# Rotating q and k with one fp32 matmul instead of two fp32r ones, and moving two GpSimd jobs, in a Perceiver block

## What was changed

The rotation takes the biased tile itself, in fp32, and the constant matrix in fp32, as one matmul; the high and low parts of the biased tile, their buffers, and the rounded copy of the constant matrix are gone. GpSimd adds b_o to the first three tiles of x ahead of its cosine products (the fourth stays behind cosine product 3), and its split of Wo waits until the last tile of q is split.

```diff
--- before.py
+++ after.py
@@ -189,9 +189,6 @@
         self.qb = [at(f"q_biased{s}", 82 + 2 * s, [P, N]) for s in range(2)]
         self.qc = [at(f"q_cos{s}", 86 + 2 * s, [P, N]) for s in range(2)]
         self.qs = [at(f"q_sin{s}", 90 + 2 * s, [P, N]) for s in range(2)]
-        self.qbh = [at(f"q_biased_hi{s}", 146 + 4 * s, [P, N], F32R) for s in range(2)]
-        self.qbl = [at(f"q_biased_lo{s}", 148 + 4 * s, [P, N], F32R) for s in range(2)]
-        self.rot = at("rotation", 94, [P, P], F32R)
         self.v = at("values", 186, [P, NT, (KV + 1) * HD])
         self.ap = [at(f"att_probs{s}", 191 + 4 * s, [P, 2, N]) for s in range(2)]
         self.apt = [at(f"att_probsT{s}", 199 + 4 * s, [P, 2, N]) for s in range(2)]
@@ -1031,7 +1028,6 @@
     o_turned, oT_hi, oT_lo, wo_done, xb, x2 = (sem(x) for x in (
         "out_turned", "outT_hi_made", "outT_lo_made", "wo_done", "x1_biased", "x2_made"))
     ln.summed_from(xb, wo_done, x2)
-    rot_made, biased_hi, biased_lo = sem("rotation_made"), sem("q_biased_hi_made"), sem("q_biased_lo_made")
     wo_loaded, wo_hi, wo_lo = sem("wo_loaded"), sem("wo_hi_made"), sem("wo_lo_made")
     PROJ_BANK, ROT_BANK, V_BANK = 2, 6, 4
     ps = m.ps
@@ -1076,20 +1072,19 @@
         @block.gpsimd
         def _(pool):
             zeros = m.const(C_ZERO).to_broadcast([P, D])
+            for t in range(NT - 1):
+                pool.wait_ge(s.ln1.h, t + 1)
+                pool.tensor_tensor(m.x[:, t, :], m.x[:, t, :], m.bo[:, :], ALU.add).then_inc(xb, 1)
             for j in range(len(tiles)):
-                pool.wait_ge(biased_hi, j + 1)
-                if j >= 2:
-                    pool.wait_ge(rotated, j - 1)
-                pool.tensor_tensor(m.qbl[j % 2][:, :], m.qb[j % 2][:, :], m.qbh[j % 2][:, :].bitcast(F32),
-                                   ALU.subtract).then_inc(biased_lo, 1)
+                pool.wait_ge(biased, j + 1)
                 if j >= 2:
                     pool.wait_ge(split_done, j - 1)
                 pool.tensor_tensor(m.qc[j % 2][:, :], m.qb[j % 2][:, :], m.const(C_COS, N), ALU.mult).then_inc(cosed, 1)
-                if j < NT:
-                    if j == NT - 1:
-                        pool.wait_ge(s.ln1.h, NT)
+                if j == NT - 1:
+                    pool.wait_ge(s.ln1.h, NT)
                     pool.tensor_tensor(m.x[:, j, :], m.x[:, j, :], m.bo[:, :], ALU.add).then_inc(xb, 1)
             pool.wait_ge(wo_loaded, 16)
+            pool.wait_ge(split_done, len(tiles))
             for c in range(QT):
                 pool.tensor_tensor(m.woh[:, c, :], m.wo[:, c, :], zeros, ALU.add).then_inc(wo_hi, 1)
             for c in range(QT):
@@ -1102,13 +1097,10 @@
         @block.tensor
         def _(pe):
             def rotate(j):
-                pe.wait_ge(biased_lo, j + 1)
+                pe.wait_ge(biased, j + 1)
                 if j >= 2:
                     pe.wait_ge(sined, j - 1)
-                else:
-                    pe.wait_ge(rot_made, 1)
-                pe.matmul(ps[:, ROT_BANK + j % 2, :], m.rot[:, :], m.qbh[j % 2][:, :], start=True, stop=False)
-                pe.matmul(ps[:, ROT_BANK + j % 2, :], m.rot[:, :], m.qbl[j % 2][:, :], start=False, stop=True).then_inc(rotated, 1)
+                pe.matmul(ps[:, ROT_BANK + j % 2, :], m.const(C_ROT, P), m.qb[j % 2][:, :], start=True, stop=True).then_inc(rotated, 1)
 
             def score(u):
                 t, first, n = units[u]
@@ -1117,7 +1109,7 @@
                 if u >= 2:
                     pe.wait_ge(exped, exps_through(u - 2))
                 elif u:
-                    pe.wait_ge(biased_hi, len(tiles))
+                    pe.wait_ge(biased, len(tiles))
                 for k in range(n):
                     i, col = head_place(u, k)
                     g, bank = (first + k) // (HEADS // KV), u % 2 * 2 + i
@@ -1143,7 +1135,7 @@
             pe.wait_ge(s.ln1.hTl, NT)
             for j in range(len(tiles)):
                 if j >= 2:
-                    pe.wait_ge(biased_hi, j - 1)
+                    pe.wait_ge(biased, j - 1)
                 project(j, slice(0 if j >= 2 else N // 2, N)).then_inc(projected, 1)
                 if j:
                     rotate(j - 1)
@@ -1241,8 +1233,6 @@
                 scale = 1.0 if kind == "k" else ATT_SCALE
                 act.activation(m.qb[j % 2][:, :], ps[:, PROJ_BANK + j % 2, :], ACT.Identity, bias=m.wT[:, col:col + 1],
                                scale=scale).then_inc(biased, 1)
-                act.activation(m.qbh[j % 2][:, :], ps[:, PROJ_BANK + j % 2, :], ACT.Identity, bias=m.wT[:, col:col + 1],
-                               scale=scale).then_inc(biased_hi, 1)
 
             def split_hi(j):
                 kind, c = tiles[j]
@@ -1261,7 +1251,6 @@
             s.ln1.scalar_keep(act, NT - 2)
             s.ln1.scalar_root(act, NT - 1)
             s.ln1.scalar_keep(act, NT - 1)
-            act.activation(m.rot[:, :], m.const(C_ROT, P), ACT.Copy).then_inc(rot_made, 1)
             act.activation(m.wT[:, R_BQ:R_BQ + QT], m.wT[:, R_BQ:R_BQ + QT], ACT.Copy, scale=ATT_SCALE).then_inc(bq_scaled, 1)
             fetch_function(act, m, ACT.Exp, 3)
             for j in range(len(tiles)):
```

## The computation

```python
def _rotary(t):
    ...
    x1, x2 = (t[..., :d // 2], t[..., d // 2:])
    t_rot = jnp.concatenate([-x2, x1], axis=-1)
    return t * cos + t_rot * sin
...
q = (x @ Wq + bq).reshape(b, s, NQ, D)
k = (x @ Wk + bk).reshape(b, s, NKV, D)
v = (x @ Wv + bv).reshape(b, s, NKV, D)
q = _rotary(q)
k = _rotary(k)
...
w = jax.nn.softmax(logits, axis=-1)
out = jnp.einsum('bhgqk,bkhd->bqhgd', w, v).reshape(b, s, NQ * D)
return out @ Wo + bo
```

## Where the time went without the edit

| | us |
|---|---|
| median of 3 runs (lowest to highest) | 824.1 (823.67 to 825.08) |
| the profiled execution, its own time | 824.37 |
| span of the profile | 822.6 |
| TensorE matmul busy (PE) | 767.6 (93%) |
| VectorE busy (DVE) | 516.0 (63%) |
| ScalarE busy (ACT) | 427.8 (52%) |
| GpSimd busy (POOL) | 339.5 (41%) |

### One profiled run, no edit

The page is one execution under the profiler, slowest core; times in us unless marked ns, Lnnn a source line. Parts: engine busy times, 40 slices in busy tenths (PEclk is TensorE's granted clock), DMA queues, the critical chain, the costliest instruction groups (busy, mean ns, idle before and its releaser), DMA issues. The chain is left out here.

```text
span 822.6 us, 10596 instructions
## 1 busy us (share of the span) xinstructions
PE 767.6 (93%) x3778; PEld 640.7 (78%) x3778; DVE 516.0 (63%) x727; ACT 427.8 (52%) x712; POOL 339.5 (41%) x260
## 2 busy tenths in 40 slices
PE   4999999999999999999978579999999979999994
PEld 3887888888888888877866479997788858888873
DVE  5324444544446445997749888754356549898983
ACT  4445554554555555774355556652213328787870
POOL 2466444475447542995236699525021000000002
PEclk9999999999999999999999869999999989999997
DMA  8552333222333212632020310020025359999963
GB/s 326 149 153 78 103 103 99 81 84 96 102 104 103 77 52 102 224 110 103 1 104 1 153 51 2 2 103 2 1 98 184 128 212 338 380 375 374 358 236 113
DMA packets 25684, 112.34 MB, mean 137 GB/s; under 512 B 3424, under 2 KB 4704, under 8 KB 18208
## 3 DMA queue, kind: packets, MB, share of 16 engines
q1 hardware_dynamic: 23888, 105.69, 36.8%
q0 software_dynamic: 1744, 5.98, 2.1%
HBM read 105.68 MB, written 6.03 MB: 136 GB/s over the span
## 5 line engine op out<-in xcount | busy, mean ns | idle before, releaser
L766 DVE TENSOR_TENSOR partial_max<-partial_max,banks 128x512 f32<-128x512 f32 x60 | 41.2, 687 | 147.4 <-PE banks L469 147.4
L694 POOL TENSOR_TENSOR ctxT_lo<-ctxT,ctxT_hi 128x512 fp32r<-128x512 f32 x64 | 82.8, 1295 | 90.0 <-ACT ctxT_hi L576 89.9
L1008 DVE TENSOR_TENSOR piece_lo<-piece,piece_hi 128x2048 fp32r<-128x2048 f32 x48 | 109.0, 2287 | 14.8 <-ACT piece_hi L998 14.5
L694 POOL TENSOR_TENSOR ctx_lo<-ctx,ctx_hi 128x512 fp32r<-128x512 f32 x64 | 84.4, 1319 | 74.7 <-ACT ctx_hi L580 74.5
L467 PE MATMUL banks<-g_hi,ctxT_hi 128*128 128x512 f32 x256 | 101.2, 395 | 3.5 <-DVE g_lo L849 2.5
L998 ACT ACTIVATE piece_hi<-piece 128x2048 fp32r<-128x2048 f32 x48 | 91.6, 1918 | 21.7 <-DMA piece<-in_pieces 21.3
L512 PE MATMUL banks<-probsT_hi,ctx_hi 128*128 128x512 f32 x256 | 100.8, 394 | 0.6 <-issue 0.4
L468 PE MATMUL banks<-g_hi,ctxT_lo 128*128 128x512 f32 x256 | 100.7, 393 | 0.0
L469 PE MATMUL banks<-g_lo,ctxT_hi 128*128 128x512 f32 x256 | 100.6, 393 | 0.0
L514 PE MATMUL banks<-probsT_lo,ctx_hi 128*128 128x512 f32 x256 | 99.7, 390 | 0.0
L513 PE MATMUL banks<-probsT_hi,ctx_lo 128*128 128x512 f32 x256 | 99.7, 389 | 0.0
(11 more groups left out here) (260 smaller groups left out, 1812.5 us busy)
## 6 DMA issues: line engine op xcount, KB each, us to landing
piece<-in_pieces SPq DMA_DIRECT2D x54, 1024.0 KB, 6.4
ctxT<-in_ctxT SPq DMA_DIRECT2D x32, 512.0 KB, 3.7
ctx<-in_ctx SPq DMA_DIRECT2D x32, 512.0 KB, 3.3
w_qv<-in_W_qv SPq DMA_DIRECT2D x4, 1024.0 KB, 5.5
sorted_rows<-blank SPq DMA_DIRECT2D x8, 256.0 KB, 4.5
w_q<-in_Wq SPq DMA_DIRECT2D x1, 2048.0 KB, 7.5
w_o<-in_Wo SPq DMA_DIRECT2D x1, 2048.0 KB, 7.9
sorted_tokens<-sorted_rows POOLq DMA_DIRECT2D x2, 1024.0 KB, 7.1
```

Source lines behind the costliest of these rows:

```text
L694: return pool.tensor_tensor(out, raw, hi.bitcast(F32), ALU.subtract)
L766: dve.tensor_tensor(part, part, ps[:, score_bank(n), :], ALU.max).then_inc(maxed, 1)
L1008: eng.tensor_tensor(lo[:, :, :], raw[:, :, :], hi[:, :, :].bitcast(F32), ALU.subtract).then_inc(self.lo_made[n % self.SLOTS], 1)
```

## On the chip

Run time went down by 1.0%.

| | before | after |
|---|---|---|
| median (lowest to highest), us | 823.88 (823.20 to 825.08) | 815.15 (813.86 to 817.37) |
| ratio to before, 95% interval | | 0.9895 [0.9871, 0.9920] |
| the profiled execution: its own time, span, us | 824.37, 822.6 | 817.37, 815.5 |

The changed kernel is 8.7 us faster by the medians.

What follows compares the result with a forecast made beforehand. It took a loop of GpSimd and VectorE, not TensorE, to pace the rotary stage; about 9 us up to the last rotation and 3 behind it, against perhaps 1 for b_o, made about 12: 812 us, between 806.5 and 816.5.

Steps and rivals of the forecast that it cites:

- The collision: Rotary stage: VectorE's sum takes 0.69 us alone, 1.76 beside GpSimd's low part; removing that operation cuts a tile from 4.40 to about 3.35.
- The tail: Behind the last rotation: Wo split only once q is split shortens split pairs and a sum, 3 us off the chain.
- the price of the fp32 matmul: Rotation on TensorE: one fp32 matmul of 512 columns costs 3.60/8 = 0.45 us, as two fp32r ones together; TensorE no obstacle.
- the forecast loop: Rotary q tiles: GpSimd and VectorE's cosine product, sum, splits and handing over, 1.10 + 0.69 + 1.39 + 0.15, about 3.35 us.
- the way to a slower kernel: fp32 matmul at twice its price, added work and a start collision delaying every tile, clock low longer in attention: near 827 us.
- The start: Start of the rotary stage: first rotation no longer waits 1.3 us for GpSimd's low part; adding b_o may cost 1 us.
- The clock and the rest: Clock probably falls in the shorter gap too, else 3 us more saved; attention and feed-forward follow shifted, TensorE-bound.

## Afterwards

### Why the prediction was right, and where its sum was off

The main cause of the gain is that GpSimd's operations no longer run beside VectorE's sums and splits: with an operation of the low part's size (128x512, one for each tile) put back 3.1 us are lost again in the tiles, and with its early split of Wo put back 2.5 us in the stretch behind them. The changed kernel measured 815.15 us, 8.7 below the 823.88 before; 12 us less, 812 us, had been forecast. Between the two profiled executions the stretch from the first to the last sine product, over the ten tiles of k and q, fell by 5.2 us, the stretch behind it to the last split by 3.3, and the start rose by 1.2.

**The collision was read rightly.** The forecast took a sum of 0.69 us alone and 1.76 us beside GpSimd's low part as a cost of the meeting, not of the work. With one GpSimd operation for each tile put back, whose result nobody waits for, the q tiles' sums rose from 0.69 to 1.56 us, the tiles from 3.59 to 4.18, the ten tiles took 3.1 us more, and the kernel took 818.98 us. So about 3.1 of the 5.2 us are the collision. The other 2.1 are not divided between the shorter chain from the bias to the rotation and the low part being longer (1.26 to 1.83 us) than the operation put back (1.09). In that run a sum that had run beside GpSimd's operation for 1.01 us ended 0.55 us after it, with 0.69 us of work in all. The Trainium skill, in SBUF — State Buffer, section "SBUF: two separate sides", says that VectorE's operations with two SBUF inputs and GpSimd's that read SBUF share a port pair as an exclusive lock, and that the later one is fully blocked. By that rule the sum stands still and doesn't slow, and the trace agrees nearly: 0.14 of the 0.69 us were done by then.

**The tail was sized rightly.** About 3 us were forecast for splitting Wo only behind q, and the stretch fell from 9.1 to 5.8. Without that wait alone the last two pairs of splits took 2.86 and 2.40 us instead of 1.39 each, the stretch took 8.25 us, and the kernel 817.20 us. So the wait gave 2.5 of the 3.3 us. The other 0.9 is the last sum, which took 1.55 us before the change and 0.69 after. It kept 0.69 without the wait too, because it began 0.03 us before GpSimd's operation and not 0.03 us behind it; so this part of the collision came or not by a hair. GpSimd's Wo split ended at 490.3 us, where it had ended at 490.4 before, so the wait cost nothing later.

**The step that failed is the price of the fp32 matmul.** The forecast said that it costs 0.45 us, what two fp32r matmuls cost together, and that TensorE is no obstacle. The gate product's eight records in 3.60 us had been divided by eight. The source has four matmuls there: an fp32 matmul leaves two records, which start 0.43 us apart, and costs 0.86 us. In the rotation it costs the same: a q tile of 3.59 us less twelve fp32r matmuls of 0.228. TensorE was busy 41.99 of 42 us from 422 to 464, against 35.44 before, and q tiles took 3.59 us where the loop of GpSimd and VectorE had been put at 3.35. With the rotation as one fp32r matmul of 0.23 us, the low part left out, the tiles took 3.39 us, near the forecast loop, ten tiles took 3.5 us less, and the kernel 810.50 us. That matmul is also cheaper than the 0.45 us forecast, but at 0.45 a q tile of TensorE would be 12 x 0.228 + 0.45 = 3.19 us, an estimate, which is under the loop too. One part of what had been named as the way to a slower kernel, the fp32 matmul at twice the price, came true; it ate a part of the gain and no more. The Trainium skill, in FP8 and Floating Point Precision, section "TensorE Precision Notes", has true fp32 as four passes through the array. If an fp32r matmul is one pass, an estimate from that page is four times its price. The trace agrees nearly: 0.86 against 0.228 us is 3.8.

**The start was mis-sized.** The forecast had the first rotation 1.3 us earlier, against 1 us that adding b_o might cost. The cost came as named: the normalised last tile took 1.65 us instead of 0.55, and TensorE went on 1.0 us later. But the first sine product came 1.2 us later, not 0.3 earlier. In that execution TensorE's clock stood at a mean of 0.62 from 420 to 424 us, after two waits of about 1 and 1.4 us; before the change it was 1.00 there. The remaining projections took 4.25 us instead of 2.98, which ate the 1.3 us, and the dearer rotation added 0.3. Three of the variants have the same early additions. With the one GpSimd operation put back and with the fp32r rotation the clock kept 1.00 in that stretch, and the first sine product came 10.2 and 9.9 us after the stage's start, against 11.5 (in the second of them the clock was low earlier, a mean of 0.57 from 416 to 420). With Wo split early it stood at 0.56 from 420 to 424, and the start took 13.0. So the dip differs between executions, and what sets it off is open. With the additions put back behind the cosine products the tile took 0.55 us again and three sums among the first four tiles collided instead; that kernel took 814.57 us, which is not told apart from 815.15. The place of the additions moved a cost and hardly removed one.

**The clock and the rest were right.** The clock fell in the shorter gap behind the last rotation too, at about 469 us, as before the change, and came back at 479 instead of 486, so the 3 us that a clock without a fall was to give didn't come. Attention and the feed-forward stage followed shifted: the gate product started 7.3 us earlier and the span ended 7.1 us earlier.

Together: the forecast's own terms, 9 us up to the last rotation and 3 behind it less 1 for b_o, add up to 11, and it said about 12. The profiles show 7.3 at the end of the stage. The dear matmul took 3.5 us and the start about 1.5 (+1.2 instead of -0.3), 5.0 in all; against that, the tiles would have given 8.7 us with the fp32r rotation (45.0 to 36.3), where 7.7 had been forecast (the 9 less 1.3 for the first rotation), and the tail gave 3.3 instead of 3. So a better loop hid 1.0 us of the miss; without that the kernel would have come out still nearer to the slow end of the forecast range, 816.5 us.

### What to carry to other kernels

An operation of one engine that shows two durations for the same shape can be a sign of a meeting: look at what GpSimd runs at those moments, and price its removal by what VectorE gets back, not by GpSimd's own time. Before a duration is taken as the price of one operation, count the operations in the source: records and operations differ. When a wait is taken out, add up what the next engine has to do in one tile; here the dearer matmul brought TensorE to 3.59 us a tile, over the 3.39 of the loop that had set the pace.

### What the runs showed of the hardware

- An fp32 matmul of 512 columns with a 128x128 weight is two records of about 0.59 us, which start 0.43 us apart, and holds TensorE for 0.86 us; with an 8-column weight the records of the gate product start 0.43 us apart too. An fp32r matmul of 512 columns takes 0.23.
- VectorE's operations meet GpSimd's also with one SBUF tile as input: the normalised tile, a tensor-scalar operation of 0.55 us, took 1.65 beside an addition of GpSimd, and 0.55 again when the additions were moved.
- Not every operation that falls into a stretch of GpSimd's work is held up: with Wo split early, from 467.50 us on, the last sum began at 468.46 and kept 0.69 us, while the pairs of splits that followed took 2.86 and 2.40. GpSimd's operation that began 0.03 us behind that sum took 1.56 us instead of 1.04. Before the change GpSimd's operation began 0.03 us ahead of the same sum and kept 1.04, and the sum took 1.55. In both cases the later one was held up.
